# Splitting the edge weights on ScalarE and GpSimd, and zeroing the first two table tiles from SyncE

## The edit

In the prologue, VectorE no longer copies the turned weights nor splits them. ScalarE copies them out of PSUM, casts the three parts, and GpSimd does the two subtractions between the casts and sets the plane of ones. The zeroing of `parts` signals by a semaphore of its own. SyncE, which loads the inputs, zeroes the first two tiles of the table after the edge loads and ahead of the small loads, with eight DMAs, and signals them done only after it has issued all small loads; ScalarE zeroes from the third tile on. VectorE's first group waits for the parts and ones just before it copies its share of them.

```diff
@@ SyncE, between the edge loads and the small loads
+            sp.wait_ge(zeros_ready, 1)
+            for t in range(ZEROED_AHEAD):
+                for quarter in range(4):
+                    cols = slice(quarter * ZEROS, (quarter + 1) * ZEROS)
+                    sp.dma_start(table[0:CELLS].rearrange("(t p c) two -> t p (c two)", p=P, c=NR)[t, :, cols], zeros
+                                 ).then_inc(first_zeroed, 16)
             sp.wait_ge(small_cleared, 3)
...
+            sp.wait_ge(first_zeroed, 64 * ZEROED_AHEAD)
+            sp.sem_inc(tiles_zeroed, ZEROED_AHEAD)
@@ ScalarE
-                act.wait_ge(quarter_zeroed, 64 * t + 64)
+                act.wait_ge(quarter_zeroed, 64 * t - 64 * (ZEROED_AHEAD - 1))
                 act.sem_inc(tiles_zeroed, 1)
-            for t in range(ZEROED_AHEAD):
-                zero_tile(t)
+            act.wait_ge(edges_turned, 4)
+            turned_weights = totals.rearrange("p a r -> p (a r)")[:, 0:ECP]
+            nc.scalar.copy(w_e[:], turned_weights).then_inc(weights_cast, 1)
+            act.wait_ge(parts_cleared, 1)
+            nc.scalar.copy(parts[:, :, 0], turned_weights).then_inc(weights_cast, 1)
+            act.wait_ge(weights_cast, 2)
+            act.sem_inc(edges_read, 1)
+            for n in range(1, 3):
+                act.wait_ge(weights_left, n)
+                nc.scalar.copy(parts[:, :, n], w_e[:]).then_inc(weights_cast, 1)
+            act.wait_ge(tiles_zeroed, ZEROED_AHEAD)
             act.wait_ge(needs_ready, 4)
@@ VectorE
-            link(nc.vector.memset(parts[:], 0.0))
+            nc.vector.memset(parts[:], 0.0).then_inc(parts_cleared, 1)
...
-            edges_of(w_e, totals, 4)
-            link(nc.vector.tensor_copy(parts[:, :, 0], w_e[:]))
-            link(nc.vector.tensor_tensor(w_e[:], w_e[:], parts[:, :, 0], ALU.subtract))
             dve.wait_ge(extremes_turned, 2)
...
-            link(nc.vector.tensor_copy(parts[:, :, 1], w_e[:]))
-            link(nc.vector.tensor_tensor(w_e[:], w_e[:], parts[:, :, 1], ALU.subtract))
...
-            nc.vector.tensor_copy(parts[:, :, 2], w_e[:])
-            nc.vector.memset(parts[:, 0:WHOLE_TILES, 3:4], 1.0)
-            link(nc.vector.tensor_scalar(parts[:, WHOLE_TILES, 3:4], partition[:], float(REST), None, ALU.is_lt))
@@ VectorE, compare_own
+                if first:
+                    dve.wait_ge(ones_parted, 2)
+                    dve.wait_ge(weights_cast, 4)
                 nc.vector.tensor_copy(parts_g[:, b], parts[:, edges, :])
@@ GpSimd
+            pool.wait_ge(parts_cleared, 1)
+            nc.gpsimd.memset(parts[:, 0:WHOLE_TILES, 3:4], 1.0).then_inc(ones_parted, 1)
+            pool.wait_ge(ones_parted, 1)
+            nc.gpsimd.tensor_scalar(parts[:, WHOLE_TILES, 3:4], partition[:], float(REST), None, ALU.is_lt
+                                    ).then_inc(ones_parted, 1)
+            for n in range(2):
+                pool.wait_ge(weights_cast, n + 2)
+                nc.gpsimd.tensor_tensor(w_e[:], w_e[:], parts[:, :, n], ALU.subtract).then_inc(weights_left, 1)
```

More of the change, by code:

```diff
@@ L269, in tables_and_products @@
     row_ready, first_keys = sem("row_ready"), sem("first_keys")
+    parts_cleared, ones_parted = sem("parts_cleared"), sem("ones_parted")
+    weights_cast, weights_left = sem("weights_cast"), sem("weights_left")
+    first_zeroed = sem("first_zeroed")
     masks_set, compared, tail_compared = sem("masks_set"), sem("compared"), sem("tail_compared")
@@ L721, in compare_tail, with compare_own @@
                 ins.then_inc(tail_compared, 1)
-            def compare_own(g, b, more=True):
+            def compare_own(g, b, more=True, first=False):
                 for j in range(G):
@@ L781, in _ @@
             dve.wait_ge(row_ready, 1)
-            compare_own(0, 0)
+            compare_own(0, 0, first=True)
             dve.wait_ge(row_ready, 2)
```

## What the kernel has to compute

```python
edge_index = jnp.stack([src, dst])
h = jnp.maximum(_layernorm(x), 0.0); x = x + _L0_gnn_ref(h, edge_index)               # 3 propagations, by degrees
h = jnp.maximum(_layernorm(x), 0.0); x = x + _L1_gnn_ref(h, edge_weight, ...)         # weighted mean of neighbours
h = jnp.maximum(_layernorm(x), 0.0); x = x + _L2_gnn_ref(h, edge_index, edge_weight, ...)  # gated Chebyshev
h = jnp.maximum(_layernorm(x), 0.0); x = x + _L3_gnn_ref(h, src, dst, ...)            # attention over the edges
```

## Where the time went without the edit

| what | before |
|---|---|
| median of 3 runs (lowest, highest) | 2437.32 us (2435.79, 2440.39) |
| profiled execution, its own time | 2439.06 us |
| its span in the profile | 2437.3 us |
| busy: PE, PEld, DVE, ACT, POOL | 1341.0, 747.6, 1786.4, 637.0, 1565.2 us |
| POOL's indirect DMAs into the table, first and last stretch | from 52.43 us to past 1544 us |

### Profiler output for the unedited kernel

One profiled execution on the slowest core, in us unless ns is written; L12 is line 12 of the kernel. 1 busy time (PEld: TensorE's weight loads), 2 busy tenths in 40 slices (PEclk: granted clock), 3 DMA queues, 4 the chain that ended last, 5 costly groups with the idle time before them and its releaser, 6 DMA issues. The chain is left out here.

```text
span 2437.3 us, 41289 instructions
## 1 busy us (share of the span) xinstructions
PE 1341.0 (55%) x13050; PEld 747.6 (31%) x13050; DVE 1786.4 (73%) x3954; ACT 637.0 (26%) x1822; POOL 1565.2 (64%) x1191
## 2 busy tenths in 40 slices
PE   2333232333233223322333670689999988999998
PEld 2222222222222222222222220333444443333334
DVE  8999999999999999999997000312231257999996
ACT  0000000013133232231111111100000137888884
POOL 1788888888888888888888678200000037888884
PEclk6555555555555555555555785899999988999997
DMA  5566666546766666665455996999998865333331
GB/s 200 162 169 197 174 162 175 149 108 162 216 163 162 192 173 175 170 176 141 108 132 134 328 303 157 364 387 350 393 397 312 306 204 155 103 106 107 104 108 49
DMA packets 251625, 477.25 MB, mean 196 GB/s; under 512 B 130645, under 2 KB 139516, under 8 KB 241820
## 3 DMA queue, kind: packets, MB, share of 16 engines
q1 hardware_dynamic: 111068, 224.90, 26.8%
q10 hardware_dynamic: 26000, 245.78, 25.3%
q0 software_dynamic: 114480, 5.67, 12.3%
HBM read 308.35 MB, written 167.91 MB: 195 GB/s over the span
## 5 line engine op out<-in xcount | busy, mean ns | idle before, releaser
L1281 POOL DMA_INDIRECT table<-held x782 | 1217.6, 1557 | 323.5 <-issue 298.2
L726 DVE SCALAR_TENSOR_TENSOR resident<-banks,ring,resident 128x1280 bf16<-128x1280 f32 (+9 forms) x790 | 694.3, 946 | 0.3 <-DVE ring L712 0.3
L1087 PE MATMUL banks<-ident,held 128*128 128x128 f32 x790 | 189.2, 426 | 880.6 <-DVE held L738 879.6
L1087 PEld LDWEIGHTS banks<-ident,held 128*128 128x128 f32 x790 | 157.6, 225 | 888.0 <-DVE held L738 886.5
L1476 DVE TENSOR_TENSOR att<-att,banks_d 128x1024 f32<-128x1024 f32 (+1 forms) x350 | 365.1, 1085 | 38.1 <-POOL att L1541 30.1
L1541 POOL TENSOR_SCALAR att<-att 128x1024 f32<-128x1024 f32 (+1 forms) x350 | 321.0, 936 | 85.8 <-ACT att L1444 85.7
L499 ACT ACTIVATE held<-held 128x128 f32<-128x128 f32 x575 | 172.0, 302 | 758.0 <-DMA weights_dram<-held 726.4
L1223 PE MATMUL banks<-ring,scaled 128*64 128x512 f32 x1170 | 315.5, 621 | 99.1 <-DMA ring<-counts_dram 93.3
L1444 ACT ACTIVATE att<-banks_d 128x1024 f32<-128x1024 f32 (+1 forms) x350 | 302.5, 915 | 80.3 <-PE banks_d L1564 80.2
L1329 POOL DMA_DIRECT2D parts_dram<-scaled x7 | 5.5, 781 | 410.8 <-DVE scaled L938 410.4
L718 DVE SCALAR_TENSOR_TENSOR scaled<-banks,ring,resident 128x1280 bf16<-128x1280 f32 x156 | 235.7, 1548 | 16.7 <-PE banks L1087 13.6
(11 more groups left out here) (225 smaller groups left out, 1507.7 us busy)
## 6 DMA issues: line engine op xcount, KB each, us to landing
table<-acc ACTq DMA_DIRECT2D x100, 800.0 KB
held<-table ACTq DMA_DIRECT2D x24, 3200.0 KB
ring<-weights_dram SPq DMA_DIRECT2D x60, 1280.0 KB, 11.8
ring<-counts_dram SPq DMA_DIRECT2D x50, 1280.0 KB, 12.5
weights_dram<-held ACTq DMA_DIRECT2D x25, 1600.0 KB, 9.2
counts_dram<-c_tile ACTq DMA_DIRECT2D x24, 1600.0 KB, 5.6
count<-counts_dram SPq DMA_DIRECT2D x150, 256.0 KB, 2.7
table<-held POOLq DMA_INDIRECT x782, 3.0
```

The source lines that it names most:

```text
L726: ins = nc.vector.scalar_tensor_tensor(equal[b][:, OWN_AT[j]:OWN_AT[j + 1]], key_row[b][:, j * P:GE], keys[:, bass.ds(g * G + j, 1)], own_ ...
L1087: ins = nc.tensor.transpose(key_row[b][:, j * P:(j + 1) * P], keys_now[:, b, j:j + 1].to_broadcast([P, P]), k["ident"][:])
L1281: nc.gpsimd.indirect_dma_start(out=table, out_offset=bass.IndirectOffsetOnAxis(ap=cell[:, slot, j:j + 1], axis=0), in_=amount[:, slot, j, ...
```

## Measured

New time over old: 0.9957, so close to no change.

| what | before | after |
|---|---|---|
| median (lowest, highest), 5 runs each | 2435.79 us (2434.81, 2440.39) | 2427.99 us (2425.09, 2428.62) |
| ratio, 95% interval | | 0.9957 (0.9945 to 0.9969) |
| profiled execution, its own time; its span | 2439.06 us; 2437.3 us | 2425.09 us; 2423.3 us |
| first scatter, last scatter of GpSimd | 52.43 us, 1544.05 us | 47.64 us, 1532.58 us |
| 240 scatters in a row without a wait | 445.86 us | 444.31 us |

The kernel became faster: by 7.8 us between the medians, by 10.5 us (0.0043 of 2435.79) by the ratio, with 7.6 to 13.4 us as its interval. The profiled execution of before was one of its longer ones and that of after the shortest of its kernel, so the 14.0 us between the spans are more than the change is worth. A scatter here is one indirect DMA of GpSimd into the table.

A forecast was written before the change was run, and what follows sets the result against it. GpSimd's chain of 782 indirect DMAs was taken to bound the first half, set by its start; a row of keys 6.5 to 8 us earlier gave 2437.3 minus about 6.8, 2430.5 us, range 2426.5 to 2436.0.

The forecast's parts named there:

- GpSimd's chain bounds the first half: First half of the kernel: GpSimd's 782 indirect DMAs, about 1.86 us each, set by their start at 52.43 us.
- 17.4 of a group's 18.6 us: Stage of the scatters: VectorE needs about 17.4 us per group, ten indirect DMAs take 18.6, so VectorE runs ahead.
- the first compare of keys would come at 26 to 27.3 us: Prologue, VectorE: its first compare hangs on the row of keys, there at 26 to 27.3 us instead of 33.88.
- two reads of the weights by ScalarE: Prologue: two ScalarE copies of 790 columns out of PSUM, about 1.5 us together, from 21.7 us.
- TensorE's 2.39 us for the row of keys: Prologue: TensorE makes the row of keys in 2.39 us once ScalarE has read the weights out twice.
- the table load that was allowed for: Prologue, ScalarE: perhaps 1.3 us more for a table load ahead of the first copy of the weights.
- the rest of the split: Prologue: two subtractions and two casts in turn, ending near 30 us, wanted only near 36, after ten compares.
- SyncE's signal that the first two tiles are zeroed: Prologue: signal behind the small loads at 35 to 43 us, against a first scatter near 45.
- everything behind the first scatter is only shifted: From the first scatter on: paced by groups, so the shift of about 6.8 us reaches the end nearly whole.

## Afterwards

### Why the prediction was right in direction and short in size

The gain has two causes of about equal size, and only one was forecast. First, VectorE no longer splits the weights ahead of its first compare of keys, so GpSimd's chain of 782 scatters, its indirect DMAs into the table, starts 4.8 us earlier (52.43 to 47.64 us). Second, with GpSimd's one-column compare, which came over with the plane of ones, each of the scatters is 6 to 7 ns shorter: the pitch, from the start of one to the start of the next, goes from 1.858 to 1.851 us, 5.1 us over 782. A third and small item is one scatter near 670 us that takes 1.82 us in place of 2.57, as in all four kernels with the compare that were traced (in two of the four another one, near 270 us, took 1.55 us in place of 2.84, but not in the changed kernel). Together that is 4.8 + 5.1 + 0.7 = 10.6 us, against 10.5 by the ratio of the times (0.9957) with 7.6 to 13.4 as its interval; that they meet so closely is partly chance, and the medians alone give 7.8. The kernel before with only that compare added gained 7.1 us; the changed kernel with the ones set by VectorE and no such compare, its first scatter at 45.27 us, gained 7.7.

Point by point:

- That GpSimd's chain bounds the first half, and is set by where it starts: right. With the ones set by VectorE the start moved by 7.2 us against the first trace of before, the pitch stayed at 1.857, and the median fell by 7.7. Nothing behind the scatters gave it back. The margin is less than thought: VectorE, put at 17.4 of a group's 18.6 us, was busy for 95.8% of the time from 840 to 1290 us, 17.8 us a group.
- That the first compare of keys would come at 26 to 27.3 us: 2 to 3 us too early; it came at 29.09. The sum was two reads of the weights by ScalarE from 21.7 us on, and then TensorE's 2.39 us for the row of keys, which held. The start wasn't 21.7: GpSimd's memset of the ones, 2.69 us, for which the sum has no term, met VectorE's first operation on the edges, and that took 3.11 us instead of 0.63, which put everything behind it 2.1 us back; with the ones set by VectorE the operation took 0.63 us and the first compare came at 26.73. And the two reads were mis-sized: they took 3.5 us (23.05 to 26.55) instead of the estimated 1.5: the plain copy took 0.82 us, but the cast into every sixth bf16 2.78. Two more differences made up for this last one: the table load that was allowed for, 1.3 us, ran at 8.07 us, well ahead, and without the hold-up the weights lay ready at 20.69 us, not 21.7. So the 26.73 falls within the forecast by luck.
- On the hold-up of VectorE's operation by GpSimd's memset the Trainium skill, page "SBUF — State Buffer", section "Who interferes with whom", says that VectorE's tensor_scalar can run, where its operands allow it, in a mode with two ports, which contends with GpSimd, and that whichever is issued first then has the shared ports for its whole length and fully blocks the other. The trace agrees: VectorE's operation started 0.05 us behind the memset and ended 0.47 us behind the memset's end, 3.11 us against 0.63 without the memset. That it ran in that mode no run here shows by itself.
- That the rest of the split, ScalarE's casts and GpSimd's subtractions, would end near 30 us, well ahead of its use: it ended at 36.54, because each cast took 2.8 and each subtraction 2.0 us. It was wanted at 37.9 and so still cost nothing.
- That SyncE's signal that the first two tiles are zeroed, forecast for 35 to 43 us, would not hold the first scatter: right. SyncE had issued its last small load at 38.07 us, and the first scatter started 2.16 us behind VectorE's choice of cells, before and after alike. The zeroing moved alone gained 2.7 us, not clear of zero, and the split moved alone 12.8.
- That everything behind the first scatter is only shifted: this is the step that failed. It took the pitch of before, about 1.86 us, for a property of the scatters, and so put any change of it at nothing. The pitch fell by 6.5 ns with an operation that the prediction had counted as a matter of the prologue: the compare that sets the ones of the last column. So 6.8 us were forecast where the ratio gives 10.5: the start moved 2 us less than thought, and the pitch gave 5 us that weren't in the sum. The median of 2427.99 us lies in the range; the ratio, taken off the median of before, gives 2425.3, just below it. That the median is that near to the forecast is luck, since the one miss made up for a part of the other.

What is left open is how the compare does it. Shown is that it is that operation: GpSimd's subtractions alone, with them a late memset of 781 columns, or in the compare's place a memset of the same column leave the pitch at 1.857, and the kernel before gets 1.8505 by the compare alone. Not shown is that it acts by running ahead of the scatters. In the kernels with it GpSimd's memset of a constant at 0.44 us, 7 us or more ahead of the compare, already took 101 to 103 ns instead of 91 to 93, so that something differs on GpSimd from the start of the execution. Whether that is the program as it is loaded, or something left by an execution before, and whether it is what shortens the scatters, the runs don't tell. A compare that stands in the program and isn't run, one behind the first scatters, and other kinds of GpSimd operation weren't tried.

### What to carry to other kernels

Where one engine repeats a thing hundreds of times, compare its time in nanoseconds before and after, not only where its chain starts: 6.5 ns in each of 782 was worth as much as moving 4.8 us of work off the path. When an earlier start gives more than the shift, undo the parts one at a time until the surplus goes with one of them. And before work is handed to an idle engine, look at what the others run in that moment: a memset of 2.7 us on an idle GpSimd cost VectorE 2.1 us on the path.

### What the runs showed of the hardware

In the four kernels with a GpSimd compare on a single column in the prologue, the median of the 782 indirect DMAs was 1545 or 1546 ns; in the six profiles without it, 1552 or 1553. The difference isn't bound to what follows the compare: a GpSimd memset of one column at 0.44 us took 101 to 103 ns in the four and 91 to 93 in the six.

A GpSimd memset of 781 columns, 2.69 us, drew VectorE's tensor_scalar of 128x896 int32 out from 0.63 to 3.11 us. A like memset of 2.70 us beside VectorE's compares of keys, run at 31.87 us in another kernel, did nothing to them: 1.02 and 0.88 us, as without it (1.01 and 0.88).

ScalarE's copy of 128x790 f32 took 0.82 us and its cast of the same into bf16 in steps of 12 bytes 2.78 to 2.83, from PSUM as from SBUF; VectorE's same cast took 1.48. The Trainium skill, page "ScalarE: Activation LUTs", section "What ACT_TABLE_LOAD costs", gives an ACTIVATE 186 ns and 0.833 ns an element, for bf16 as for f32; worked out for 790 elements that is an estimate of 0.84 us. The copy agrees, the cast doesn't, and whether type or step is to blame wasn't tried.

TensorE's clock made no difference here. The first profile of the kernel before had this span and mean granted clock:

```profile
core 0: 2437.3 us, clock 0.690
```

The profile of the same kernel, taken again:

```profile
core 0: 2437.4 us, clock 0.962
```

From 60 to 1290 us, in the stage of the scatters, the granted clock was 0.50 of full speed (1.2 GHz) in the first and 1.00 (2.4 GHz) in the second, with TensorE busy for about 30% in both. The scatters took 1553 and 1552 ns and the spans agree, since GpSimd bounds that stage.
